# Attention scores and their transposes on two 64-row halves of TensorE

## The chip, the cores and the metric

One core of a Trainium2 chip runs the whole program. The time is device microseconds (us) of one execution. The kernel before takes 606.51 us as the median of three runs (605.8 to 607.09). One more execution was profiled; it took 606.01 us, and the profiler's span of it, from the first to the last instruction, is 604.1 us.

## The reference, cut to what matters

A transformer block with adaptive layer norm on x of shape 16 x 256 x 256 (16 batches, 256 tokens, 256 channels), 16 heads of depth 16, all in float32:

```python
h = adaln(x, cond, Wss1, bss1)                  # layer norm, scale and shift per batch
q, k, v = split(h @ Wqkv + bqkv)                # 16 heads, depth 16
scores = q @ k.T / sqrt(16) + attn_mask + attn_bias
scores = where(key_padding_mask, big_neg, scores)
w = softmax(scores)                             # 256 x 256 for each head
x = x + (w @ v) @ Wproj + bproj
h2 = adaln(x, cond, Wss2, bss2)
return x + gelu(h2 @ Wmlp1 + bmlp1) @ Wmlp2 + bmlp2
```

## The kernel before, in words

Every engine has its own program, written out by hand; semaphores join them. Nothing is scheduled by a planner, so each engine does its work in the order of the code.

Float32 products are made of fp32r pieces: each operand is split in a rounded part (hi) and a rest (lo), and `products` (L772 to L774) adds hi x hi, hi x lo and lo x hi. For the scores the three products are folded into one. The parts of q and k go to a scratch in DRAM (`save_parts`, L210) and come back stacked (`load_stack`, L224): rows 0 to 15 of the array hold q_hi and k_hi, rows 16 to 31 q_hi and k_lo, rows 32 to 47 q_lo and k_hi. The stack tile has 96 rows; rows 48 to 95 hold zeros, written once by GpSimd (L297). One matmul of 96 rows, 128 queries and 256 keys then gives a score tile (L815).

The attention of one batch is `batch(b)`, eight steps s of one head pair each; batches 2 to 13 run in a hardware loop, the others are written out. In step s TensorE (`batch`, L925 and on) does `scores` for the two query halves of pair s and `transpose_scores` for pair s-3 (L827), in turns of two matmuls and four transposes. Between them it does the other work of the step: q, k and v of the next batch (steps 0, 1, 2), `attend` (L841, softmax times v, on four 32-column parts of the array; steps 1, 3, 5, 7), transposes of the layer-normed x (L781), of the attention output (L853, L862), and the projection (step 7).

VectorE adds the bias to each score tile and takes the row maximum (`bias_and_max`, L598), four instructions a pair, each with a read of its accumulator, then the step's other work: layer norm (L489 to L502), the lo parts of q and k (L569), v (L581, L588), normalizing (L605, L608), the lo parts of h and of the attention output (L513, L613), the bias tile of the next batch (L563) and the first residual (L619). GpSimd subtracts the maximum (`shift_unit`, L288) and takes the power in the layer norm (L277). ScalarE takes the exponential of the transposed tiles (L382). SyncE issues nearly all DMAs.

What couples them around the change: PSUM has two banks for scores, two for transposes, two for `attend`, two for other jobs. `scores` of a unit (one query half of a pair) waits until VectorE has done the unit before last (`wait(pe, maxed, 2 * (n - 1))`). The four transposes of a unit wait for GpSimd's subtraction and for the exponential that last read their bank. The first scores of a batch half wait for the stack (`stack_loaded`).

After the attention the MLP runs (L772 to L774 with `gelu`), batch by batch, until the end.

## Time and profile before

| what | value |
|---|---|
| median of three runs | 606.51 us |
| profiled execution | 606.01 us |
| its span | 604.1 us |
| TensorE matmul busy | 575.1 us (95%) |
| TensorE weight load busy | 520.6 us (86%) |
| VectorE busy | 496.5 us (82%) |
| GpSimd busy | 353.4 us (59%) |
| ScalarE busy | 288.2 us (48%) |
| chain that ended last | PE 90%, DVE 5%, DMA 2% |

PE stands for TensorE, PEld for its weight loads, DVE for VectorE, ACT for ScalarE, POOL for GpSimd, SP for SyncE. A share over the whole span mixes three stretches: the start until the first scores at 38.56 us, the attention until about 404 us, and the MLP. The matmuls are pipelined, and a group's duration is longer than the distance from one start to the next; the distances are what adds up. The attention loop repeats with a period that can be read off two rows of an instruction that VectorE does once a batch.

### The profile page before, as it was taken

Reading aid. Unit: us, or ns where it says so; the run is one execution under the profiler, and the core shown is the slowest. Engines: PE = TensorE matmul, PEld = TensorE weight load, DVE = VectorE, ACT = ScalarE, POOL = GpSimd, SP = SyncE. Lnnn points to the kernel's source line nnn. Section 1 sums busy time; section 2 is a strip of 40 time slices with the busy share of each in tenths; the row PEclk is TensorE's granted clock in tenths of the full one; section 3 lists DMA queues with packets and bytes.
Section 4 is the critical chain, followed back from the end, with each engine's and each line's share of the span. In section 5 each row is a group of like instructions: output and inputs, shape, how many; then the busy total and the mean of one; then the engine's idle time right before and its main releaser. Section 6 shows DMA issues by size and latency. Waiting matters only on the chain.

```text
span 604.1 us, 16724 instructions
## 1 busy us (share of the span) xinstructions
PE 575.1 (95%) x5219; PEld 520.6 (86%) x5219; DVE 496.5 (82%) x1680; ACT 288.2 (48%) x570; POOL 353.4 (59%) x335
## 2 busy tenths in 40 slices
PE   1769999999999999999999999998999999999998
PEld 1758888888888888888888888787999999999998
DVE  7768999999999999999999999984665766676564
ACT  0415655656556556565565566565243234224330
POOL 5458888789789789788788788992112112111200
PEclk9978999999999999999999999999999999999999
DMA  8498977777786796797787786600000100000011
GB/s 300 148 126 141 153 115 122 140 94 141 139 102 131 140 111 122 139 109 134 128 112 141 109 126 125 81 19 1 18 17 17 35 17 17 32 20 17 17 36 35
DMA packets 56958, 56.29 MB, mean 93 GB/s; under 512 B 4420, under 2 KB 55784, under 8 KB 56936
## 3 DMA queue, kind: packets, MB, share of 16 engines
q1 hardware_dynamic: 56016, 54.54, 53.2%
q10 hardware_dynamic: 920, 1.47, 0.7%
q8 instruction: 12, 0.20, 0.2%
q14 instruction: 10, 0.08, 0.0%
HBM read 35.02 MB, written 20.97 MB: 93 GB/s over the span
## 4 chain that ended last, share of the span: by engine, by line
PE 90%; DVE 5%; DMA 2%; issue 2%; POOL 1%; ACT 0%; SPq 0%; DVEq 0%; POOLq 0%
PE trans_ps L827 18%; PE scores_ps L815 10%; PE attn_ps L841 10%; PE attn_ps L773 5%; PE attn_ps L772 5%; PE attn_ps L774 5%; PE job_y L772 3%; PE job_y L781 3%; PE scores_ps L772 3%; PE trans_ps L772 3%; PE job_x L772 3%; PE trans_ps L774 3%; PE scores_ps L774 3%; PE trans_ps L773 3%; PE scores_ps L773 3%; PE job_x L774 2%
## 5 line engine op out<-in xcount | busy, mean ns | idle before, releaser
L288 POOL TENSOR_TENSOR shifted<-shifted,row_max 128x512 f32<-128x512 f32 x256 | 272.7, 1090 | 65.2 <-DVE row_max L598 63.5
L598 DVE CUSTOM_DVE_ANT_0 shifted<-scores_ps,bias 128x256 f32<-128x256 f32 x512 | 185.9, 418 | 16.4 <-PE scores_ps L815 14.4
L382 ACT ACTIVATE probs_t<-trans_ps 128x512 f32<-128x512 f32 x256 | 150.2, 598 | 89.5 <-PE trans_ps L827 84.0
L827 PE MATMUL trans_ps<-ident,shifted 128*128 128x128 f32 x1024 | 154.5, 273 | 0.0
L815 PE MATMUL scores_ps<-stack 96*128 96x256 f32 x512 | 121.6, 320 | 6.9 <-DMA stack<-qk_parts 4.3
L827 PEld LDWEIGHTS trans_ps<-ident,shifted 128*128 128x128 f32 x1024 | 119.5, 141 | 0.0
L359 ACT ACTIVATE hT<-job_y,mod 128x256 f32<-128x256 f32 x64 | 32.6, 560 | 126.0 <-PE job_y L781 110.6
L815 PEld LDWEIGHTS scores_ps<-stack 96*128 96x128 f32 x512 | 79.2, 195 | 12.1 <-issue 4.8
L277 POOL TENSOR_TENSOR ln_rs<-ln_ve,minus_half 128x2 f32<-128x2 f32 x32 | 22.4, 700 | 112.5 <-DVE ln_ve L495 112.4
L841 PE MATMUL attn_ps<-probs_t,v_ones 128*32 128x256 f32 x1024 | 68.5, 385 | 0.7 <-ACT probs_t L382 0.7
L772 PE MATMUL attn_ps<-w_hi,gelu_hi 128*128 128x256 f32 x240 | 68.6, 286 | 0.0
L773 PE MATMUL attn_ps<-w_lo,gelu_hi 128*128 128x256 f32 x240 | 67.5, 281 | 0.0
L774 PE MATMUL attn_ps<-w_hi,gelu_lo 128*128 128x256 f32 x240 | 67.4, 281 | 0.0
L841 PEld LDWEIGHTS attn_ps<-probs_t,v_ones 128*32 128x32 f32 x1024 | 26.7, 109 | 22.5 <-issue 10.5
L774 PEld LDWEIGHTS attn_ps<-w_hi,gelu_lo 128*128 128x128 f32 x240 | 45.3, 189 | 0.0
L772 PEld LDWEIGHTS attn_ps<-w_hi,gelu_hi 128*128 128x128 f32 x240 | 45.2, 189 | 0.0
L773 PEld LDWEIGHTS attn_ps<-w_lo,gelu_hi 128*128 128x128 f32 x240 | 45.2, 188 | 0.0
L738 DVE TENSOR_TENSOR result<-attn_ps,tokens 128x512 f32<-128x512 f32 x15 | 10.4, 692 | 41.7 <-PE attn_ps L774 41.7
L502 DVE TENSOR_SCALAR xhat<-tokens,ln_mv,ln_rs 128x256 f32 (+1 forms) x64 | 41.0, 682 | 3.4 <-POOL ln_rs L277 3.4
L666 DVE TENSOR_TENSOR gelu_lo<-shifted,gelu_hi 128x512 fp32r<-128x512 f32 x60 | 41.5, 692 | 2.0
L598 DVE DVE_READ_ACCUMULATOR2_ANT row_max<- 128x1 f32 x512 | 41.7, 81 | 0.0
L310 POOL TENSOR_TENSOR tokens<-tokens,b_row 128x512 f32 (+1 forms) x16 | 20.6, 1287 | 29.1 <-DVE xhat L502 29.1
(135 smaller groups left out, 1257.5 us busy)
## 6 DMA issues: line engine op xcount, KB each, us to landing
qk_parts<-qk SPq DMA_DIRECT2D x64, 256.0 KB, 2.3
stack<-qk_parts SPq DMA_DIRECT2D x128, 128.0 KB, 6.3
stack<-qk_parts SPq DMA_DIRECT2D x32, 256.0 KB, 4.5
tokens<-in_x_dram SPq DMA_DIRECT2D x16, 256.0 KB, 6.4
out_dram<-result SPq DMA_DIRECT2D x15, 256.0 KB, 2.1
probs_t<-in_L_cond_Wmlp_dram SPq DMA_DIRECT2D x1, 1024.0 KB, 9.1
result<-in_L_cond_Wmlp_dram SPq DMA_DIRECT2D x4, 256.0 KB, 6.7
shifted<-in_L_cond_Wqkv_dram SPq DMA_DIRECT2D x1, 768.0 KB, 6.6
```

Source lines behind the costliest of these rows:

```text
L288: pool.tensor_tensor(s, s, row_max[:, u, :].unsqueeze(2).to_broadcast([P, 2, S]), ALU.subtract).then_inc(shift_done, 1)
L359: act.activation(hT[:, t], job_y[:, t], ACT.Identity, scale=mod[:, 4 * layer + t, bass.ds(b, 1)], bias=mod[:, 4 * layer + CT + t, bass.ds( ...
L382: act.activation(probs_t[:, 2 * (p % 4) + kt], trans_ps[kt][:], ACT.Exp).then_inc(exp_done, 1)
L502: dve.tensor_scalar(xhat[:, t], tokens_of(b)[:, t], ln_mv[:, t, 0:1], ln_rs[:, t:t + 1], ALU.subtract, ALU.mult).then_inc(xhat_ready, 1)
L598: dve.tensor_tensor_reduce(out=shifted[:, u % 8, k], in0=scores_ps[qt][:, k], in1=bias[:, qt], scale=1.0, scalar=-FLT_MAX, op0=ALU.add, op ...
L666: dve.tensor_tensor(g_lo[:, part], gelu[:, part], g_hi[:, part].bitcast(F32), ALU.subtract).then_inc(gelu_split, 1)
L772: pe.matmul(out, l_hi, r_hi, start=(n == 0), stop=False)
L773: pe.matmul(out, l_hi, r_lo, start=False, stop=False)
L774: last = pe.matmul(out, l_lo, r_hi, start=False, stop=(n == len(terms) - 1))
L815: last = pe.matmul(scores_ps[qt][:, k], stack[:, h // HALF, 0, h % HALF, qt * P:(qt + 1) * P], stack[:, h // HALF, 1, h % HALF], start=Tru ...
L827: last = pe.transpose(trans_ps[kt][:, k, qt * P:(qt + 1) * P], shifted[:, 2 * (p % 4) + qt, k, kt * P:(kt + 1) * P], ident[:])
L841: last = pe.matmul(attn_ps[g // 2][32 * k:32 * k + 32, g % 2], v_ones[:, kt, h, :], probs_t[:, 2 * ((h // 2) % 4) + kt, h % 2], start=(kt ...
```

## The change

The stack of a head keeps 48 rows, and two heads lie one above the other, in rows 0 to 47 and 64 to 111 (names in the code: `half` 0 and 1). `scores` handles a head pair at once: for each query half it issues one matmul on rows 0 to 47 into one PSUM bank and one on rows 64 to 111 into another. A unit of VectorE is now one head with both query halves, not both heads with one query half. Three banks take the scores in turns (`SCORE_BANKS`), and `attend` has one bank where it had two. `transpose_scores` also handles a pair at once: each transpose of 128 rows becomes two, of rows 0 to 63 and rows 64 to 127, each with 128 stationary columns and 64 columns of the identity, into two different banks. ScalarE's exponential reads a bank that holds 64-row halves and writes with a stride of 128 columns.

The scratch in DRAM is laid out with the depth outermost, so that a load reads four heads of one depth as one run of 4 KB (before 1 KB). A batch is saved by 8 DMAs of 128 KB (before 4 of 256 KB) and loaded by 12 of 128 KB (before 2 of 256 KB and 8 of 128 KB); the bytes are the same. The columns of the q and k weights are reordered on VectorE when they are rounded and split: four instructions of 256 elements where there was one, each way. The zeros of rows 48 to 95 are not needed, and the memset of GpSimd is gone.

```diff
-    ROWS = 96
+    ROWS = 3 * D
+    SCORE_BANKS = (0, 1, 2, 0, 1, 2, 0, 1, 2, 0, 1, 2, 0, 1, 2, 0)
...
-    parts = nc.dram_tensor("qk_parts", (B, 2, 4, HALF, D, S), F32, kind="Internal").ap()
+    parts = nc.dram_tensor("qk_parts", (B, 2, 4, D, HALF, S), F32, kind="Internal").ap()
...
-        stack_mem = sb("stack", [P, 2, 2, HALF, S], F32R)
-        stack = stack_mem[0:ROWS]
+        stack = sb("stack", [P, 2, 2, HALF // 2, S], F32R)
...
-        scores_ps = [bank("scores_ps0"), bank("scores_ps1")]
+        scores_ps = [bank("scores_ps0"), bank("scores_ps1"), bank("scores_ps2")]
         trans_ps = [bank("trans_ps0"), bank("trans_ps1")]
-        attn_ps = [bank("attn_ps0"), bank("attn_ps1")]
+        attn_ps = bank("attn_ps")
...
-                sp.dma_start(parts[bass.ds(b, 1), j, x0:x0 + 2].rearrange("o x h d n -> (h d) (o x) n"),
-                             qk[:, x0:x0 + 2, j].bitcast(F32)).then_inc(parts_saved[j], 16)
+                for part in range(x0, x0 + 2):
+                    sp.dma_start(parts[bass.ds(b, 1), j, part].rearrange("o d h n -> (o h) d n"),
+                                 qk[:, part, j].bitcast(F32)).then_inc(parts_saved[j], 16)
...
+                    sp.wait_ge(parts_saved[t], 64 * b + 64)
                     sp.nop(nofuse=True)
                     if not first:
-                        sp.wait_ge(scores_ready, UNITS * (b - 1) + HALF * (j + 1))
+                        sp.wait_ge(scores_ready, UNITS * (b - 1) + HALF * (t + 1))
                     sp.nop(nofuse=True)
-                    for r, sides, x0, n in ((0, slice(0, 2), Q_HI, 2), (1, slice(0, 1), Q_HI, 1), (1, slice(1, 2), K_LO, 1),
-                                            (2, slice(0, 1), Q_LO, 1), (2, slice(1, 2), K_HI, 1)):
-                        src = parts[bass.ds(b, 1), j, x0:x0 + n].rearrange("o x h d n -> d (o x h) n")
-                        sp.dma_start(stack[r * D:(r + 1) * D, j, sides].rearrange("d s h n -> d (s h) n").bitcast(F32),
-                                     src).then_inc(stack_loaded[j], 16)
+                    for half in range(2):
+                        heads = slice(4 * half, 4 * half + 4)
+                        for r, sides in ((0, slice(Q_HI, K_HI + 1)), (1, slice(Q_HI, K_LO + 1, 2)), (2, slice(Q_LO, K_HI + 1, 2))):
+                            row = 64 * half + r * D
+                            src = parts[bass.ds(b, 1), t, sides, :, heads].rearrange("o x d m n -> d (o x) (m n)")
+                            sp.dma_start(stack[row:row + D, t].rearrange("d s m n -> d s (m n)").bitcast(F32),
+                                         src).then_inc(stack_loaded[t], 16)
...
-            pool.memset(stack.bitcast(F32), 0.0).then_inc(stack_zeroed, 1)
...
-            def exp_unit(b, p, kt):
-                n = UNITS * b + 2 * p + kt
-                act.wait_ge(transposed, n + 1)
-                if kt == 0:
+            def exp_unit(b, p, half):
+                act.wait_ge(transposed, PAIRS * b + p + 1)
+                if half == 0:
                     wait(act, attended, GROUPS * b + p // 2 - 1)
-                act.activation(probs_t[:, 2 * (p % 4) + kt], trans_ps[kt][:], ACT.Exp).then_inc(exp_done, 1)
+                pair = probs_t[:, 2 * (p % 4):2 * (p % 4) + 2].rearrange("p j t (q r) -> p (j t q) r", r=P)
+                act.activation(pair[:, :, 64 * half:64 * half + 64],
+                               trans_ps[half][:].rearrange("p j (t r) -> p (j t) r", r=64), ACT.Exp).then_inc(exp_done, 1)
...
-            dve.tensor_copy(wqkv_hi[:], wqkv_raw).then_inc(wqkv_rounded, 1)
...
+            def heads_apart(w, c, half):
+                return w[:, c, 0:2 * H].rearrange("p (t h m d) -> p t h m d", h=2, m=4, d=D)[:, :, half]
+            def heads_mixed(w, c, half):
+                return w[:, c, 0:2 * H].rearrange("p (t m h d) -> p t h m d", h=2, m=4, d=D)[:, :, half]
+            halves = [(c, half) for c in range(CT) for half in range(2)]
+            for part in halves:
+                dve.tensor_copy(heads_apart(wqkv_hi, *part), heads_mixed(wqkv_raw, *part)).then_inc(wqkv_rounded, 1)
+            dve.wait_ge(wqkv_rounded, 4)
+            for part in halves:
+                dve.tensor_tensor(heads_apart(wqkv_lo, *part), heads_mixed(wqkv_raw, *part),
+                                  heads_apart(wqkv_hi, *part).bitcast(F32), ALU.subtract).then_inc(wqkv_split, 1)
...
-                for k in range(2):
-                    dve.tensor_tensor_reduce(out=shifted[:, u % 8, k], in0=scores_ps[qt][:, k], in1=bias[:, qt],
+                for qt in range(TT):
+                    dve.tensor_tensor_reduce(out=shifted[:, u % 8, qt], in0=scores_ps[SCORE_BANKS[u]][:, qt], in1=bias[:, qt],
                                              scale=1.0, scalar=-FLT_MAX, op0=ALU.add, op1=ALU.max,
-                                             accum_out=row_max[:, u, k:k + 1]).then_inc(maxed, 1)
+                                             accum_out=row_max[:, u, qt:qt + 1]).then_inc(maxed, 1)
...
+            def last_in_bank(u):
+                return max(v for v in range(u - UNITS, u) if SCORE_BANKS[v % UNITS] == SCORE_BANKS[u])
+            def scores(b, p):
+                if p % 4 == 0:
+                    pe.wait_ge(stack_loaded[p // 4], 16 * 6 * (b + 1))
+                wait(pe, maxed, 2 * (UNITS * b + max(last_in_bank(2 * p), last_in_bank(2 * p + 1)) + 1))
+                pe.nop(nofuse=True)
+                for qt in range(TT):
+                    for half in range(2):
+                        rows = slice(64 * half, 64 * half + ROWS)
+                        last = pe.matmul(scores_ps[SCORE_BANKS[2 * p + half]][:, qt],
+                                         stack[rows, p // 4, 0, p % 4, qt * P:(qt + 1) * P], stack[rows, p // 4, 1, p % 4],
+                                         start=True, stop=True)
+                        if qt == TT - 1:
+                            last.then_inc(scores_ready, 1)
+            def transpose_scores(b, p):
+                n = UNITS * b + 2 * p
+                pe.wait_ge(shift_done, n + 2)
+                wait(pe, exp_done, n)
+                pe.nop(nofuse=True)
                 for k in range(2):
-                    h = 2 * p + k
-                    last = pe.matmul(scores_ps[qt][:, k], stack[:, h // HALF, 0, h % HALF, qt * P:(qt + 1) * P],
-                                     stack[:, h // HALF, 1, h % HALF],
-                                     start=True, stop=True)
-                last.then_inc(scores_ready, 1)
-            def transpose_scores(b, p, kt):
-                n = UNITS * b + 2 * p + kt
-                if kt == 0:
-                    pe.wait_ge(shift_done, n + 2)
-                wait(pe, exp_done, n - 1)
-                for k in range(2):
-                    for qt in range(TT):
-                        last = pe.transpose(trans_ps[kt][:, k, qt * P:(qt + 1) * P],
-                                            shifted[:, 2 * (p % 4) + qt, k, kt * P:(kt + 1) * P], ident[:])
+                    for kt in range(2):
+                        for qt in range(TT):
+                            for half in range(2):
+                                rows = slice(64 * half, 64 * half + 64)
+                                last = pe.transpose(trans_ps[half][:, k, (2 * kt + qt) * 64:(2 * kt + qt + 1) * 64],
+                                                    shifted[rows, 2 * (p % 4) + k, qt, kt * P:(kt + 1) * P], ident[rows, rows])
...
-                    wait(pe, attn_evacuated, 2 * b - 1 + g // 2)
+                    wait(pe, attn_evacuated, 2 * b + g // 2)
                 for kt in range(2):
                     for k in range(4):
                         h = 4 * g + k
-                        last = pe.matmul(attn_ps[g // 2][32 * k:32 * k + 32, g % 2], v_ones[:, kt, h, :],
-                                         probs_t[:, 2 * ((h // 2) % 4) + kt, h % 2], start=(kt == 0), stop=(kt == 1),
+                        last = pe.matmul(attn_ps[32 * k:32 * k + 32, g % 2], v_ones[:, kt, h, :],
...
-                    for half in range(2):
-                        if cur:
-                            scores(b, s, half)
-                        if s >= 3 and cur:
-                            transpose_scores(b, s - 3, half)
-                        if s < 3 and prev:
-                            transpose_scores(b - 1, s + 5, half)
+                    if cur:
+                        scores(b, s)
+                    if s >= 3 and cur:
+                        transpose_scores(b, s - 3)
+                    if s < 3 and prev:
+                        transpose_scores(b - 1, s + 5)
```

On TensorE, in the loop body for one batch, the stretch from step 1 to the end of its `attend`; before:

```order
L815 MATMUL scores_ps<-stack 128x256 [waits maxed]
L815 MATMUL scores_ps<-stack 128x256
L827 MATMUL trans_ps<-ident,shifted 128x128 [waits exp_done,shift_done]
L827 MATMUL trans_ps<-ident,shifted 128x128 x3
L815 MATMUL scores_ps<-stack 128x256 [waits maxed]
L815 MATMUL scores_ps<-stack 128x256
L827 MATMUL trans_ps<-ident,shifted 128x128 [waits exp_done]
L827 MATMUL trans_ps<-ident,shifted 128x128 x3
L841 MATMUL attn_ps<-probs_t,v_ones 32x256 [waits exp_done]
L841 MATMUL attn_ps<-probs_t,v_ones 32x256 x7
```

The same stretch after the change:

```order
L840 MATMUL scores_ps<-stack 128x256 [waits maxed]
L840 MATMUL scores_ps<-stack 128x256 x3
L856 MATMUL trans_ps<-ident,shifted 128x64 [waits shift_done,exp_done]
L856 MATMUL trans_ps<-ident,shifted 128x64 x15
L870 MATMUL attn_ps<-probs_t,v_ones 32x256 [waits exp_done]
L870 MATMUL attn_ps<-probs_t,v_ones 32x256 x7
```

Four score matmuls stand together and then sixteen transposes, where two and four took turns; what waits is the first of each group, for both heads.

On GpSimd at the start of the program, before:

```order
L277 TENSOR_TENSOR ln_rs<-ln_ve,minus_half 128x2 [waits ln_var_eps,half_ready]
L297 MEMSET stack 96x8192
L294 TENSOR_TENSOR w_lo<-probs_t,w_hi 128x1024 [waits w_rounded]
L277 TENSOR_TENSOR ln_rs<-ln_ve,minus_half 128x2 [waits xhat_ready,ln_var_eps]
L294 TENSOR_TENSOR w_lo<-probs_t,w_hi 128x1024 [waits w_rounded]
```

And after:

```order
L279 TENSOR_TENSOR ln_rs<-ln_ve,minus_half 128x2 [waits ln_var_eps,half_ready]
L296 TENSOR_TENSOR w_lo<-probs_t,w_hi 128x1024 [waits w_rounded]
L279 TENSOR_TENSOR ln_rs<-ln_ve,minus_half 128x2 [waits xhat_ready,ln_var_eps]
L296 TENSOR_TENSOR w_lo<-probs_t,w_hi 128x1024 [waits w_rounded]
```

The memset that stood behind the first power is gone; the next instruction waits for weights.

On SyncE, the saves and loads of the first batch, before:

```order
L210 DMA qk_parts<-qk 128x2x256 [waits q_split]
L210 DMA qk_parts<-qk 128x2x256 [waits k_split]
L224 DMA stack<-qk_parts 16x16x256 [waits stack_zeroed,parts_saved0]
L224 DMA stack<-qk_parts 16x8x256 x4
L224 DMA stack<-qk_parts 16x16x256 [waits parts_saved1]
L224 DMA stack<-qk_parts 16x8x256 x4
```

And after:

```order
L211 DMA qk_parts<-qk 8x16x256 [waits q_split]
L211 DMA qk_parts<-qk 8x16x256
L211 DMA qk_parts<-qk 8x16x256 [waits k_split]
L211 DMA qk_parts<-qk 8x16x256
L227 DMA stack<-qk_parts 16x2x1024 [waits parts_saved0]
L227 DMA stack<-qk_parts 16x2x1024 x5
L227 DMA stack<-qk_parts 16x2x1024 [waits parts_saved1]
L227 DMA stack<-qk_parts 16x2x1024 x5
```

Each save is issued in two, and each half of the stack is loaded by six DMAs where it was five.

## Rows read from the trace of the kernel before

**Rows 1.** The page: busy us, share of the span and instructions of each engine.

```profile
PE 575.1 (95%) x5219; PEld 520.6 (86%) x5219; DVE 496.5 (82%) x1680; ACT 288.2 (48%) x570; POOL 353.4 (59%) x335
```

**Rows 2.** Windows: length, busy us of PE, PEld, DVE, ACT, POOL, clock, DMA share.

```profile
58.28:358.35 300.07, 300.07 (x2901) 258.21 (x2901) 287.21 (x1118) 176.68 (x326) 247.79 (x236) 1.00 0.80 125
36.80:50.40 13.60, 10.63 (x43) 9.50 (x44) 7.61 (x36) 1.46 (x3) 8.23 (x9) 0.50 0.96 156
```

**Rows 3.** Timeline of VectorE over one batch: start us, us, instruction, idle before.

```profile
196.97 1.52 DVE L563 SCALAR_TENSOR_TENSOR bias<-pad_keys,base_bias 128x512 f32<-128x512 f32 x1
...
199.24 0.42 DVE L598 CUSTOM_DVE_ANT_0 shifted<-scores_ps,bias 128x256 f32<-128x256 f32 x1
...
199.59 0.42 DVE L598 CUSTOM_DVE_ANT_0 shifted<-scores_ps,bias 128x256 f32<-128x256 f32 x1
...
202.07 0.41 DVE L598 CUSTOM_DVE_ANT_0 shifted<-scores_ps,bias 128x256 f32<-128x256 f32 x1
...
204.82 0.42 DVE L598 CUSTOM_DVE_ANT_0 shifted<-scores_ps,bias 128x256 f32<-128x256 f32 x1 [0.51 <-PE scores_ps L815]
...
220.15 1.52 DVE L563 SCALAR_TENSOR_TENSOR bias<-pad_keys,base_bias 128x512 f32<-128x512 f32 x1
```

**Rows 4.** Waits of VectorE from 58 to 359 us: total, times, longest.

```profile
DVE shifted L598 <- PE scores_ps L815: 6.9, 13, 0.7
```

**Rows 5.** Waits of VectorE from 358.3 to 405 us.

```profile
DVE shifted L598 <- PE scores_ps L815: 1.3, 2, 0.7
```

**Rows 6.** Timeline of TensorE, from the last transposes of step 1 on.

```profile
201.14 0.60 PE L827 MATMUL trans_ps<-ident,shifted 128*128 128x128 f32 x4
201.68 1.07 PE L841 MATMUL attn_ps<-probs_t,v_ones 128*32 128x256 f32 x16
202.68 0.38 PE L772 MATMUL job_y<-hT_hi,wqkv_hi 128*128 128x256 f32 x1
202.90 0.28 PE L773 MATMUL job_y<-hT_lo,wqkv_hi 128*128 128x256 f32 x1
203.01 0.28 PE L774 MATMUL job_y<-hT_hi,wqkv_lo 128*128 128x256 f32 x1
```

**Rows 7.** Groups by line and shape: busy us, mean ns of one.

```profile
L827 PE MATMUL trans_ps<-ident,shifted 128*128 128x128 f32 x1024 | 154.5, 273 | 0.0
...
L841 PE MATMUL attn_ps<-probs_t,v_ones 128*32 128x256 f32 x1024 | 68.5, 385 | 0.7 <-ACT probs_t L382 0.7
...
L502 DVE TENSOR_SCALAR xhat<-tokens,ln_mv,ln_rs 128x256 f32 x48 | 23.1, 522 | 0.0
```

**Rows 8.** Timeline of all engines before the first scores.

```profile
5.77 6.92 POOL L297 MEMSET stack<- 96x8192 f32 x1
5.86 7.30 DVE L502 TENSOR_SCALAR xhat<-tokens,ln_mv,ln_rs 128x256 f32<-128x256 f32 x2 [0.90 <-POOL ln_rs L277]
...
6.81 0.48 SPq L196 DMA_DIRECT2D bias<-in_mask_SxS_ff_dram  x1
...
14.23 0.96 DVE L530 CAST wqkv_hi<-shifted 128x1536 fp32r<-128x1536 f32 x1
...
20.93 0.55 PE L772 MATMUL scores_ps<-hT_hi,wqkv_hi 128*128 128x256 f32 x1 [3.15 <-DVE hT_lo L513]
...
27.80 0.47 DVE L624 SCALAR_TENSOR_TENSOR qk<-trans_ps,bias_cols,qk 128x256 fp32r<-128x256 f32 x1
...
28.78 4.73 SPq L224 DMA_DIRECT2D stack<-qk_parts  x10
...
38.56 1.19 PE L815 MATMUL scores_ps<-stack 96*128 96x256 f32 x4 [4.28 <-DMA stack<-qk_parts]
```

**Rows 9.** DMA issues: times, KB each, median us from issue to landing.

```profile
shifted<-in_L_cond_Wqkv_dram SPq DMA_DIRECT2D x1, 768.0 KB, 6.6
...
bias<-in_mask_SxS_ff_dram SPq DMA_DIRECT2D x2, 128.0 KB, 10.5
```

**Rows 10.** Waits of VectorE from 39 to 58.3 us.

```profile
DVE shifted L598 <- PE scores_ps L815: 6.3, 5, 2.5
```

77 lines of the change are left out of this document (36 added, 41 removed).

## The prediction

> **What bounds the kernel now.** I read the page first. The matmul side of TensorE is busy 95% of the span, VectorE 82% [rows 1], which says only that TensorE is the first suspect. The windows say more. From 58.28 to 358.35 us, thirteen batches of the attention loop, TensorE is busy all 300.07 us at the full clock, but VectorE is busy 287.21 of them, GpSimd 247.79 [rows 2]. So two engines are nearly full, and what the loop can win is what VectorE still waits for. Its timeline gives the period: the bias instruction comes at 196.97 and again at 220.15, 23.18 us a batch, and in between VectorE has one wait worth naming, 0.51 us for scores at step 2, behind TensorE's heavy step 1 [rows 3]. Over the thirteen batches these waits add up to 6.9 us [rows 4]; batches 14 and 15 have 1.3 us more [rows 5]. That is nearly all that a faster TensorE can bring before 404 us. After it the MLP runs, which the change leaves alone.
>
> The start is a chain of its own. VectorE begins two layer-norm instructions at 5.86 and ends them 7.30 us later, right beside the 6.92 us memset of the stack on GpSimd [rows 8]. Elsewhere the same instruction takes 522 ns [rows 7]. Everything up to the first scores at 38.56 hangs on it: the first q products at 20.93, the last lo part of k at 27.80, the loads of the stack from 28.78 on, and the wait for them [rows 8].
>
> **The change part by part.** *Scores.* In a run of plain products a matmul of 256 columns starts 0.11 to 0.12 us after the one before (203.01 - 202.90, to two digits) [rows 6], and a score matmul streams as many columns, so I take 0.117. Four of them a pair cost 0.47 us. On two halves of the array, into two banks, two run beside each other: 0.23 us. The trace has no row-half matmuls. The nearest thing is `attend`, on four column parts: its 16 matmuls take 1.07 us together, and with 385 ns for one the starts lie (1.07 - 0.385) / 15 = 0.046 us apart [rows 6, 7], while each streams 256 columns, which alone take 0.11 us. So parts of this array do run beside each other. Bounds: 0.23 us saved per pair, or nothing.
>
> *Transposes.* Four take 0.60 us and one 273 ns, so one costs (0.60 - 0.273) / 3 = 0.109 us [rows 6, 7], and the eight of a pair 0.87 us. After the change there are sixteen, each with the same 128 stationary columns and 64 moving ones. If the moving columns set the 0.109 us, one half costs 0.055 and two go side by side: 8 x 0.055 = 0.44 us. If the weight load sets it, and loads of two halves overlap, it is 8 x 0.109 = 0.87 us, no gain. If nothing overlaps, it lies between 0.87 and 16 x 0.109 = 1.74 us. I take 0.44, as 128 moving columns take about as long here as 256 of fp32r, so the moving side looks slow and the load has room.
>
> The Trainium skill (TensorE: Matmul & The Clock Gate, "Wait — 56ns, not 53.3ns?") has a rule that speaks against many small matmuls: with decoding in software each matmul costs about 62 ns of the sequencer. By it the sixteen transposes would take 0.99 us, more than the eight before, and that is one of the rivals below. The 0.046 us between the starts of `attend` is shorter than that, so the trace doesn't bear it out.
>
> *Changes of the array's division.* Each change between whole-array, column and row work leaves a gap. `attend` shows both sides. The transposes before it start at 201.14 and their four times 0.109 end at 201.58; `attend` starts at 201.68, so 0.10 us goes in. Coming out, the second product starts 0.22 us after the first (202.90 - 202.68) where 0.117 is usual, and the first starts some 0.1 us after the last columns of `attend` have streamed: 0.2 us out [rows 6]. Now a batch has four visits, eight changes. Then scores and transposes are one row-half group in each step, and steps 0 to 5 and 7 have other work behind them: eighteen changes. Ten more at 0.15 to 0.2 us are 1.5 to 2.0 us a batch; I take 1.8. The Trainium skill (TensorEngine Tiling (Array Packing), "Key Properties") says that a change of tiling mode drains the engine; by that rule the ten gaps are certain, and the sum has them.
>
> Sum for TensorE per batch: 8 x (0.23 + 0.43) = 5.3 us less, 1.8 more, so 3.5 us less than 23.18, 19.7 us. It is then no longer the last; VectorE is. VectorE's instructions keep their number and shapes (256 elements from PSUM, four a pair), so its batch stays at 23.18 - 0.51 = 22.67 us. Does a new wait appear? Scores of pair 1 are released by the first unit of pair 0, two instructions of 0.35 us, so 0.70 us into VectorE's step 0. From there to the scores of pair 2 TensorE has 0.24 us of scores, 0.44 transposes, 0.9 `attend`, 12 x 0.117 = 1.4 k products, 0.5 of changes and 0.4 until the next scores are out, 3.9 us. VectorE needs them after the rest of its step 0 (202.07 - 199.24 - 0.70 = 2.13) and its step 1 (204.82 - 0.51 - 202.07 = 2.24), 4.4 us later [rows 3]: half a microsecond of room at the tightest place. I keep the whole 6.9 us but 0.3: 6.6 us, bounds 0 and 6.9. Exponentials and GpSimd's subtractions lie three steps ahead of their users and keep their lengths; one `attend` bank is free again at least a step before it is needed: nothing.
>
> *Batches 14 and 15 and the tail.* The 1.3 us of waits go; after the last scores three pairs of transposes save 3 x 0.43 us, of which the added changes take 0.8: 0.5 us.
>
> *Memset.* Without it the two instructions take 2 x 0.522 = 1.04 us: 6.26 us earlier for all that follows. What is late next: the mask, issued at 6.81 and landed 10.5 us later [rows 8, 9], 17.3 us, with VectorE wanting it at about 17.2: up to 1 us, I take 0.5. The q, k, v weights land 6.6 us after an issue in the first two microseconds [rows 9], just after the layer norm: nothing. Their reordering makes eight instructions of 256 elements. One lies between 0.16 us (a sixth of the 0.96 us cast [rows 8]) and 0.52 us, so the eight take 1.3 to 4.2 us where the old two took some 1.9; they lie while TensorE does the modulation products, where VectorE waits anyway: nothing, 1 us if that cover is too short. SyncE issues one more save before the loads and one more load in the first half, each 0.47 us (4.73 / 10 [rows 8]): 0.9 us. So the first scores come 6.3 - 0.5 - 0.9 = 4.9 us earlier.
>
> *Stack loads.* From the issue at 28.78 to the first scores 9.8 us pass [rows 8] for 768 KB. The bytes and the 16 destination rows of a DMA stay, the runs grow from 1 to 4 KB. No row shows such a load: bounds 0 and 5 us. VectorE waits 6.3 us in batch 0, 2.5 of them for the first scores [rows 10]; TensorE runs there at half clock for 13.6 us [rows 2], where shorter groups help. For both together I take 1.5 us, near the end without gain.
>
> Sum: 6.6 + 1.3 + 0.5 + 4.9 + 1.5 = 14.8 us. From the profiled 606.01 us that is 591.2; the median of the runs is 0.5 higher, so 591.7, and I say 591.5 us.
>
> **The rivals.** *Transposes don't get shorter* (weight loads or issue bound them): TensorE then wins 8 x 0.23 = 1.9 us and loses 1.8 to the changes, the loop keeps its 23.18 us, and only the start and batch 0 gain: 606.5 - 6.4 = 600. For it: sixteen loads of 128 columns; against it: the 0.046 us of `attend`. *Halves don't overlap, or the changes cost more*: scores 0.47, transposes 0.87, changes 1.8 us, so 25.0 us a batch on TensorE, 16 x 1.8 = 29 us lost and 6.4 won: 629 us, slower. It decides from a net 0.4 us a batch on (6.4 / 16). A clock that falls under the lighter load would end on the same side; the only half-clock stretch, 36.8 to 50.4, followed 4.28 us of idle TensorE [rows 2, 8], and the loop would have none that long. *Longer runs make the loads quick*: the first scores another 4 us earlier, no idle stretch to lower the clock, 2 us more in batch 0: 585.5.
>
> **How the numbers follow.** Forecast 0.58, quick loads 0.17, transposes no shorter 0.14, slower cases 0.11. The forecast's own range is 587 to 596: its terms with bounds of their own (new waits, mask, weights, loads) move it by some 4.5 us either way. The range for 8 in 10 takes in the quick loads and the unshortened transposes: 582 to 602. What a measurement can tell from no change is 0.2%, 1.2 us. Faster 0.86, within it 0.03, slower 0.11.
>
> **What would show it.** In the profile after: the layer-norm pair near 1 us and the first scores near 33.5; starts of transposes in one bank about 0.055 us apart; a period of 22.7 us with VectorE's waits for scores near zero, and TensorE with idle time behind VectorE's maxima. A period of 23.2 or more says that a step on TensorE was wrong; first scores before 31, that the loads were.

## The result and the profile after

| | before | after |
|---|---|---|
| median of six runs | 606.8 us | 602.3 us |
| lowest and highest | 605.8, 607.76 | 600.86, 604.6 |
| profiled execution | 606.01 us | 601.50 us |
| its span | 604.1 us | 599.7 us |

The ratio is 0.9928, with an interval of 0.9902 to 0.9954: faster by 4.5 us. The forecast was 591.5 us, 14.8 us of gain within 582 to 602. The sign came out, the size didn't: less than a third of the gain arrived, and the median lies just above the range.

The page of the changed kernel: the span, then busy us, share and instructions of each engine; the granted clock in 40 slices; shares of the chain that ended last; and the transposes as a group with their mean.

```profile
span 599.7 us, 19022 instructions
...
PE 533.6 (89%) x6243; PEld 462.7 (77%) x6243; DVE 494.6 (82%) x1687; ACT 278.9 (47%) x570; POOL 345.2 (58%) x334
...
PEclk9957999999999999999999999899999999999999
...
PE 38%; DVE 35%; issue 17%; DMA 5%; SPq 3%; DVEq 2%; ACT 0%
...
L856 PE MATMUL trans_ps<-ident,shifted 64*128 64x64 f32 x2048 | 88.6, 226 | 0.9 <-issue 0.7
```

Against [rows 1] TensorE has lost 41.5 us of busy time and VectorE 1.9. The chain was 90% TensorE and is now shared with VectorE. So the engine that was full has been relieved by nine times what the end shows. The clock row has a half-speed dip in its third slice, and a small one near the 26th.

**Where the 4.5 us come from.** The boundaries are the first scores, the bias tiles of batches 1 and 14, VectorE's last instruction on scores (402.93 and 398.84 us) and the last write of the result; each is one instruction in both records.

| stretch | before | after | difference | forecast |
|---|---|---|---|---|
| until the first scores | 38.56 | 33.73 | -4.83 | -4.9 |
| first scores to the bias tile of batch 1 | 19.72 | 21.80 | +2.08 | -1.5 |
| bias tile of batch 1 to that of batch 14 | 301.00 | 300.42 | -0.58 | -6.6 |
| bias tile of batch 14 to VectorE's last scores | 43.65 | 42.89 | -0.76 | -1.3 |
| VectorE's last scores to the last write | 199.02 | 198.71 | -0.31 | -0.5 |
| sum | | | -4.40 | -14.8 |

The start is as forecast in its sum. Its rows in the timeline of all engines:

```profile
5.84 0.74 DVE L507 TENSOR_SCALAR xhat<-tokens,ln_mv,ln_rs 128x256 f32<-128x256 f32 x2 [0.90 <-POOL ln_rs L279]
...
14.54 0.55 PE L790 MATMUL scores_ps<-hT_hi,wqkv_hi 128*128 128x256 f32 x1 [3.35 <-DVE hT_lo L518]
...
17.98 2.55 DVE L653 TENSOR_TENSOR base_bias<-bias,base_bias 128x512 f32<-128x512 f32 x1 [0.72 <-DMA bias<-in_mask_SxS_ff_dram]
...
22.48 0.47 DVE L642 SCALAR_TENSOR_TENSOR qk<-trans_ps,bias_cols,qk 128x256 fp32r<-128x256 f32 x1
...
24.88 7.54 SPq L227 DMA_DIRECT2D stack<-qk_parts  x12
...
33.73 0.80 PE L840 MATMUL scores_ps<-stack 48*128 48x256 f32 x4 [4.73 <-DMA stack<-qk_parts]
```

Without the memset the layer-norm pair takes 0.74 us, not 7.30 [rows 8]; the first q product comes 6.39 us earlier (20.93 - 14.54), and 1.56 of that is lost again until the scores. VectorE, which waits 0.72 us for the mask, comes to the last lo part of k 5.32 us earlier (27.80 - 22.48). The first load of the stack is issued only 3.90 us earlier (28.78 - 24.88), behind eight saves where there were four. From this issue to the first scores 8.85 us pass where 9.78 did, so the loads give 0.93 us back.

This start is less steady than the agreement suggests. In the profile of the first experiment below, whose program is the same up to here, the mask is in time and the first scores come at 32.24 us, 1.49 earlier.

In the loop TensorE is relieved, too. Its timeline from the end of step 0's v products on:

```profile
196.75 0.28 PE L792 MATMUL job_x<-hT_hi,wqkv_lo 128*128 128x256 f32 x1
197.48 0.51 PE L840 MATMUL scores_ps<-stack 48*128 48x256 f32 x4 [0.45 <-DVE row_max L616]
197.79 0.69 PE L856 MATMUL trans_ps<-ident,shifted 64*128 64x64 f32 x16
198.41 1.07 PE L870 MATMUL attn_ps<-probs_t,v_ones 128*32 128x256 f32 x16
199.41 0.38 PE L790 MATMUL job_y<-hT_hi,wqkv_hi 128*128 128x256 f32 x1
199.64 0.28 PE L791 MATMUL job_y<-hT_lo,wqkv_hi 128*128 128x256 f32 x1
```

Scores and transposes of a pair and `attend` fit between 197.48 and 199.41: 1.93 us. The four scores take 0.31 us until the transposes start, the sixteen transposes 0.62 with the change to `attend`. And TensorE now waits, as in its waits from 60 to 350 us (engine, line, what for: total, times, longest):

```profile
PE job_x L882 <- DVE v_next L601: 16.5, 13, 1.3
PE scores_ps L840 <- DVE row_max L616: 12.9, 20, 1.1
PE scores_ps L840 <- DMA stack<-qk_parts: 2.3, 4, 1.3
```

VectorE, on the other hand, has next to no wait for scores left in the same stretch:

```profile
DVE shifted L616 <- issue: 1.8, 11, 0.2
DVE shifted L616 <- PE scores_ps L840: 1.2, 2, 1.1
```

Of the 6.9 us in [rows 4] about 5 are gone. Yet the period, 23.18 us in [rows 3], is 23.10, from the bias instruction in VectorE's timeline (217.365 - 194.265 in the record's third digit):

```profile
194.26 1.52 DVE L583 SCALAR_TENSOR_TENSOR bias<-pad_keys,base_bias 128x512 f32<-128x512 f32 x1
...
217.37 1.52 DVE L583 SCALAR_TENSOR_TENSOR bias<-pad_keys,base_bias 128x512 f32<-128x512 f32 x1
```

So VectorE's own instructions have become longer. The view of one tile, `xhat`, shows which: the two layer-norm instructions of this batch with the shortest, median and longest duration in ns, first before, then after:

```profile
L502 DVE TENSOR_SCALAR xhat<-tokens,ln_mv,ln_rs x2: 403/638/873, 207.0 to 207.8; 128x256 f32 x2
```

```profile
L507 DVE TENSOR_SCALAR xhat<-tokens,ln_mv,ln_rs x2: 409/789/1169, 203.9 to 205.0; 128x256 f32 x2
```

The second keeps its 0.4 us, and the first grew from 873 to 1169 ns, 0.29 us a batch. Beside it, GpSimd after; the first and the last row are its subtraction, which is there sixteen times a batch:

```profile
201.23 1.04 POOL L290 TENSOR_TENSOR shifted<-shifted,row_max 128x512 f32<-128x512 f32 x1
202.23 0.70 POOL L279 TENSOR_TENSOR ln_rs<-ln_ve,minus_half 128x2 f32<-128x2 f32 x1
202.89 2.04 POOL L290 TENSOR_TENSOR shifted<-shifted,row_max 128x512 f32<-128x512 f32 x2
```

and VectorE at that place:

```profile
203.91 1.50 DVE L507 TENSOR_SCALAR xhat<-tokens,ln_mv,ln_rs 128x256 f32 x2
```

GpSimd works without a gap until 204.93 (202.89 + 2.04), and the first of the two `xhat` instructions, begun at 203.91, ends at 205.08. Before, the same instruction ended 0.15 us behind a subtraction as well: 10.90 against 10.75 us after the bias tile, now 10.82 against 10.67. VectorE comes to it 0.37 us earlier and is let go only 0.08 us earlier. That is the period's 0.08.

### The profile page after: what moved, and what is told of

It is laid out like the page before. It is cut to its first block, busy times and chain, and to the rows that moved or that the text cites. A ratio compares the mean times of both kernels' runs of the same rounds, so it can differ in the third digit from the quotient of the medians.

```text
span 599.7 us, 19022 instructions
## 1 busy us (share of the span) xinstructions
PE 533.6 (89%) x6243; PEld 462.7 (77%) x6243; DVE 494.6 (82%) x1687; ACT 278.9 (47%) x570; POOL 345.2 (58%) x334
## 4 chain that ended last, share of the span: by engine, by line
PE 38%; DVE 35%; issue 17%; DMA 5%; SPq 3%; DVEq 2%; ACT 0%
DVE shifted L616 20%; PE attn_ps L791 5%; PE attn_ps L790 5%; PE attn_ps L792 5%; DVE qk L589 3%; DVE row_max L616 3%; PE scores_ps L790 3%; PE scores_ps L791 3%; PE scores_ps L792 3%; PE trans_ps L790 3%; PE trans_ps L792 2%; PE trans_ps L791 2%; DMA bias<-in_mask_SxS_ff_dram 2%; DMA stack<-qk_parts 2%; DVE v_ones L608 2%
## 5 line engine op out<-in xcount | busy, mean ns | idle before, releaser
L386 ACT ACTIVATE probs_t<-trans_ps 128x512 f32<-128x512 f32 x256 | 139.0, 595 | 136.3 <-PE trans_ps L856 134.6
L840 PE MATMUL scores_ps<-stack 48*128 48x256 f32 x512 | 66.9, 337 | 30.2 <-DVE row_max L616 21.8
L856 PE MATMUL trans_ps<-ident,shifted 64*128 64x64 f32 x2048 | 88.6, 226 | 0.9 <-issue 0.7
L856 PEld LDWEIGHTS trans_ps<-ident,shifted 64*128 64x128 f32 x2048 | 81.6, 142 | 3.6 <-issue 1.7
L840 PEld LDWEIGHTS scores_ps<-stack 48*128 48x128 f32 x512 | 41.3, 192 | 51.9 <-issue 46.5
L870 PE MATMUL attn_ps<-probs_t,v_ones 128*32 128x256 f32 x1024 | 70.3, 393 | 1.2 <-ACT probs_t L386 1.2
L684 DVE TENSOR_TENSOR gelu_lo<-shifted,gelu_hi 128x512 fp32r<-128x512 f32 x60 | 41.5, 692 | 2.0
L507 DVE TENSOR_SCALAR xhat<-tokens,ln_mv,ln_rs 128x256 f32 (+1 forms) x64 | 36.4, 610 | 4.0 <-POOL ln_rs L279 4.0
```

Source lines behind the costliest of these rows:

```text
L386: act.activation(pair[:, :, 64 * half:64 * half + 64], trans_ps[half][:].rearrange("p j (t r) -> p (j t) r", r=64), ACT.Exp).then_inc(exp_ ...
L507: dve.tensor_scalar(xhat[:, t], tokens_of(b)[:, t], ln_mv[:, t, 0:1], ln_rs[:, t:t + 1], ALU.subtract, ALU.mult).then_inc(xhat_ready, 1)
L684: dve.tensor_tensor(g_lo[:, part], gelu[:, part], g_hi[:, part].bitcast(F32), ALU.subtract).then_inc(gelu_split, 1)
L840: last = pe.matmul(scores_ps[SCORE_BANKS[2 * p + half]][:, qt], stack[rows, p // 4, 0, p % 4, qt * P:(qt + 1) * P], stack[rows, p // 4, 1, ...
L856: last = pe.transpose(trans_ps[half][:, k, (2 * kt + qt) * 64:(2 * kt + qt + 1) * 64], shifted[rows, 2 * (p % 4) + k, qt, kt * P:(kt + 1) ...
L870: last = pe.matmul(attn_ps[32 * k:32 * k + 32, g % 2], v_ones[:, kt, h, :], probs_t[:, 2 * ((h // 2) % 4) + h % 2, kt], start=(kt == 0), s ...
```

## The experiments

**Theory 1.** The loop's gain stops at GpSimd: the first `xhat` can't end before the subtraction that runs beside it, and the power of the layer norm, 0.70 us, stands in the middle of GpSimd's gap-free train of subtractions, so it delays that end. **Theory 2.** The rest of the loop is TensorE's or the stack load's after all, and `xhat` grows because there is room. The power can be moved: behind the second subtraction of a batch (u = 1) GpSimd still has a gap.

```diff
-                    if u == 3 and not first:
+                    if u == 1 and not first:
                         rstd(b + 2)
```

> The changed kernel, with GpSimd's power of the layer norm (0.70 us) behind the second subtraction of a batch instead of the fourth. Theory 1 (GpSimd's train): in the changed kernel VectorE's first layer-norm instruction of step 2 starts at 9.65 us after the bias tile, but ends only at 10.82, when the subtraction that GpSimd started at 9.63 is over; GpSimd works without a gap from 5.96 to 10.67, and the power is in this train. Behind the second subtraction GpSimd idles from 5.18 to 5.96, so there the power is nearly free, the train ends about 0.35 us earlier, and the period falls from 23.10 to some 22.75 us: 14 batches x 0.35 = 4.9 us, 597.5 us. Theory 2 (TensorE still sets the period through the 0.17 us that VectorE waits for scores at step 2): the period stays at 23.1, the time at 602 us.

Measured: **597.69 us** (five runs, 596.66 to 598.81), ratio to before 0.9852 [0.9832, 0.9872]. The period is 22.81 (213.88 - 191.07), and `xhat` is back at its old value; here the tile's view over two batches, the timeline of the bias tile behind it:

```profile
L507 DVE TENSOR_SCALAR xhat<-tokens,ln_mv,ln_rs x4: 400/638/875, 200.7 to 224.3; 128x256 f32 x4
```

```profile
191.07 1.52 DVE L583 SCALAR_TENSOR_TENSOR bias<-pad_keys,base_bias 128x512 f32<-128x512 f32 x1
...
213.88 1.52 DVE L583 SCALAR_TENSOR_TENSOR bias<-pad_keys,base_bias 128x512 f32<-128x512 f32 x1
```

One instruction of 0.70 us, put two subtractions earlier on an engine that is busy 58% of the span, about doubles the gain of the change. Theory 1 holds: 0.29 us a batch come back, all that the first `xhat` had grown. From the bias tile of batch 1 to that of batch 14 the two profiles differ by 3.20 us (300.42 and 297.22). The rest of the medians' 4.6 us isn't the loop's: in the profiles the start gives 1.49 us and what follows batch 14's bias tile takes 1.4 back.

The Trainium skill (SBUF — State Buffer, "SBUF: two separate sides") describes such a wait: VectorE and GpSimd share one port pair under an exclusive lock, taken by a VectorE instruction in a two-port mode or (against a GpSimd instruction that reads SBUF) with two inputs in SBUF, and the second of the two engines to come is blocked until the first is done. The trace agrees with a block of this kind: `xhat` ends 0.15 us behind the subtraction, whether it takes 0.87 or 1.17 us.

The same edit in the kernel before tells whether the power was late there already, or became late by the change.

> The kernel before, with the same move of GpSimd's power. Theory 1: here VectorE reaches the layer norm at 10.02 us, behind its 0.51 us wait for scores, and GpSimd's train is held by the same late scores, so the move frees nothing: period 23.18 us, 606.5 us. Rival: the place of the power costs by itself, whatever TensorE does; then this kernel wins about 0.35 us a batch as well, 601.5 us.

Measured: 606.09 us (604.83 to 607.39), ratio 0.9994 [0.9981, 1.0006], period 23.19 (220.24 - 197.05). Nothing. VectorE's wait at step 2 is still 0.51 us and the first `xhat` still takes 0.87. GpSimd trades the power for a wait, and begins the subtractions at the same place as before, 8.7 us after the bias tile:

```profile
205.77 2.04 POOL L288 TENSOR_TENSOR shifted<-shifted,row_max 128x512 f32<-128x512 f32 x2 [0.64 <-DVE row_max L598]
```

It waits for VectorE's maxima, which come late because VectorE waited for scores. So the power's place costs 0.29 us a batch exactly from the moment on at which TensorE is relieved.

**Do the halves pay at all, and which of them?** The changed kernel with whole transposes again; the scores stay on halves, each head has a bank of its own for its transposes:

```diff
-                            for half in range(2):
-                                rows = slice(64 * half, 64 * half + 64)
-                                last = pe.transpose(trans_ps[half][:, k, (2 * kt + qt) * 64:(2 * kt + qt + 1) * 64],
-                                                    shifted[rows, 2 * (p % 4) + k, qt, kt * P:(kt + 1) * P], ident[rows, rows])
+                            last = pe.transpose(trans_ps[k][:, kt, qt * P:(qt + 1) * P],
+                                                shifted[:, 2 * (p % 4) + k, qt, kt * P:(kt + 1) * P], ident[:])
```

> The changed kernel with the transposes done whole again: eight of 128 x 128 a pair in place of sixteen halves, one PSUM bank for each head, exponentials without the stride; the scores stay paired on the row halves. Theory: the halves save (0.87 - 0.50) us a pair, 3.0 us a batch, and six changes of the array's division a batch, 1.2 us. TensorE, which had some 3 us to spare a batch, then needs about 24.3 us, more than VectorE's 23.1, and becomes the last again: 15 x 1.2 = 18 us slower than the changed kernel, about 620 us. Rival (the halved transposes bring nothing that counts): period 23.1 us, 602 us.

Measured: 622.12 us (620.7 to 625.75), ratio 1.0244 [1.0219, 1.0269], period 24.57 (229.23 - 204.66). VectorE's waits from 60 to 350 us:

```profile
DVE shifted L614 <- PE scores_ps L838: 22.2, 24, 1.8
```

and one pair on TensorE:

```profile
196.52 0.50 PE L838 MATMUL scores_ps<-stack 48*128 48x256 f32 x4
196.95 1.09 PE L852 MATMUL trans_ps<-ident,shifted 128*128 128x128 f32 x8
197.98 1.07 PE L866 MATMUL attn_ps<-probs_t,v_ones 128*32 128x256 f32 x16
```

The eight whole transposes take 1.03 us to `attend` where the sixteen halves took 0.62 (198.41 - 197.79): 0.41 us a pair. And the way from scores to transposes is 0.43 us where it was 0.31; the division of the array now changes there. Half scores alone make the kernel slower than before, and together with the halved transposes, in one division, they pay. Halved transposes with whole scores were not run.

**What a change of division costs.** The kernel before, its stack read on 48 rows instead of 96, without the memset: nothing else. Scores and transposes then have different divisions, and they take turns twice a pair.

```diff
-    ROWS = 96
+    ROWS = 48
...
-            pool.memset(stack.bitcast(F32), 0.0).then_inc(stack_zeroed, 1)
...
-            sp.wait_ge(stack_zeroed, 1)
```

> The kernel before with stacks of 48 rows: the zeros in rows 48 to 95 and their memset on GpSimd are gone, all else as before, so score matmuls stand alone on the lower row half and the transposes on the whole array. The memset's theory: the two layer-norm instructions at the start fall from 7.30 to about 0.75 us and the first scores come 5.5 to 6 us earlier than 38.56. The changes of the array's division: each score group is now entered and left with a change of 0.2 us (in the changed kernel two whole-to-half changes cost 0.10 us of gap and 0.10 us of a weight load that isn't hidden), 32 of them a batch where there were none, some 6 us on a TensorE that has no time to spare: period near 29 us and time near 680 us. If changes cost nothing when half of the rows are unused, the period stays at 23.2 and the time falls to 600.5 us.

Measured: **681.19 us** (677.07 to 681.7), ratio 1.1213 [1.1177, 1.1248]. The period is 28.38 (227.44 - 199.06), 5.19 us more; over the 32 additional changes of a batch that is 0.16 us each, in line with the 0.15 to 0.2 of the prediction. TensorE is busy all 290 us from 60 to 350, as it was before, so what it takes longer goes into the period. Its timeline shows the changes:

```profile
200.43 0.50 PE L813 MATMUL scores_ps<-stack 48*128 48x256 f32 x2
200.86 0.66 PE L825 MATMUL trans_ps<-ident,shifted 128*128 128x128 f32 x4
201.45 0.50 PE L813 MATMUL scores_ps<-stack 48*128 48x256 f32 x2
```

Two scores and four transposes, 1.02 us; alone, two scores are 0.23 and four transposes 0.44. The Trainium skill (TensorEngine Tiling (Array Packing), "Key Properties") says that a change of tiling mode drains the engine. The trace agrees that such a change costs time, and here a change of the row count alone does. The first scores come at 32.35 us, 6.2 earlier than before: that is the worth of the memset with the old list of DMAs. The changed kernel's 33.73 is 1.4 us later, but as its own start differs by as much from one execution to the next, the cost of its saves, loads and weights isn't shown by this.

**Batch 0.** The windows of the stretches at half clock (length; busy us of TensorE, its weight loads, VectorE, ScalarE and GpSimd; granted clock, DMA share and GB/s), after:

```profile
30.94:51.42 20.48, 14.45 (x120) 11.17 (x122) 12.02 (x54) 4.18 (x8) 12.99 (x13) 0.50 0.76 142
382.50:385.90 3.40, 3.40 (x42) 2.01 (x39) 2.71 (x15) 1.09 (x2) 2.62 (x4) 0.50 0.49 80
```

Before, TensorE's clock was at 0.50, the lower of its two levels (1.2 of 2.4 GHz), for 13.6 us [rows 2]; now it is for 20.48 us. In both kernels it fell while TensorE waited for the stack, 4.28 us [rows 8] and 4.73 us. VectorE's waits for scores from 33 to 60 us are 8.5 us, against 6.3 in [rows 10]:

```profile
DVE shifted L616 <- PE scores_ps L840: 8.5, 6, 3.0
```

To see what the clock alone is worth, TensorE gets 36 matmuls without use in that wait, before the first scores:

```diff
             q_tiles(1)
+            for _ in range(36):
+                pe.matmul(scores_ps[2][:, 1], wqkv_hi[:, 0, 0:P], hT_hi[:, 0], start=True, stop=True)
```

> The changed kernel, with 36 matmuls of 256 columns more on TensorE behind the first q products of batch 1, into a bank that nothing reads before it is written again, so that TensorE doesn't idle for 4.73 us while the first stack is loaded. Theory 3 (half clock): the changed kernel ran at half clock from 30.94 to 51.42 us, the kernel before from 36.75 to 50.4, and VectorE waited 8.5 us for scores in batch 0 (before 6.3). Without the idle stretch the clock stays up, the 2.5 us wait of step 2 (v products at half clock) and the 1.6 us wait of step 6 mostly go: 3 to 4 us, 598.5 us. Rival: the clock falls anyway, as TensorE has little to do in the first steps of batch 0; then at most 1 us, 602 us.

Measured: 601.79 us (600.23 to 602.42), ratio 0.9918 [0.99, 0.9937]. Batch 0 does what was expected: from the first scores to the bias tile of batch 1 it takes 16.87 us, not 21.80, 4.9 less, at full clock. But the median is only 0.5 us lower than the changed kernel's, within the spread of both, and the two profiled spans are equal, 599.7 us. The windows and TensorE's timeline show why:

```profile
29.10:52.80 23.70, 16.02 (x203) 12.88 (x204) 17.75 (x72) 7.66 (x15) 18.61 (x18) 1.00 0.84 146
52.90:56.30 3.40, 3.40 (x30) 3.28 (x26) 2.78 (x13) 1.09 (x2) 2.04 (x2) 0.50 1.04 139
90.50:93.80 3.30, 3.30 (x32) 2.68 (x33) 3.02 (x15) 0.25 (x1) 2.86 (x4) 0.50 0.46 149
```

```profile
52.49 0.50 PE L840 MATMUL scores_ps<-stack 48*128 48x256 f32 x4 [2.85 <-DMA stack<-qk_parts]
```

A batch 0 that is through sooner finds the stack of batch 1 not loaded: TensorE waits 2.85 us at 49.6, the clock falls behind it, and batch 1 takes 25.75 us where it took 22.65. Three more stretches of 3.4 us at half clock follow (at 90.5, 230.4 and 387.4 us; the last has its like in the changed kernel, at 382.5), and the batches that hold the first two take 0.5 and 1.3 us longer. In sum, 3.1 + 0.5 + 1.3, the 4.9 us are given back. So the expectation's mechanism was right for batch 0 and wrong for the program: the loads of the first batches bound it next.

How long the clock stays down is not explained. Of these runs, the ones with scores on 96 rows have 13.6 us at half clock in that stretch (before, and the last experiment below), the second experiment has 3.4 and 10.2. Those with scores on 48 rows mostly have more: after and the first experiment 20.5, the kernel before on 48 rows 3.4 and 20.5, that with whole transposes 23.9, that with loads on two queues (below) 20.5; only the one with two copies on ScalarE (below) has 10.2 and 3.4. The lighter transposes don't account for it, as the run with whole transposes has the longest stretch.

**VectorE next.** With the power moved, VectorE is the engine that sets the period. Two of its instructions can go to ScalarE, which is busy 47% of the span: the copy of v beside its ones (0.79 us) and the rounding of h (0.81 us), once a batch each.

```diff
+            def install_v_act(b):
+                act.wait_ge(v_evacuated, b + 1)
+                act.wait_ge(attended, GROUPS * b)
+                act.activation(v_ones[:, :, :, 0:D], v_next[:].rearrange("p t (h d) -> p t h d", d=D), ACT.Copy).then_inc(v_installed, 1)
+            def round_h_act(i):
+                act.wait_ge(h_modulated, 2 * i + 2)
+                act.activation(hT_hi[:], hT[:], ACT.Copy).then_inc(h_rounded, 1)
...
-                    if s == 3 and cur and qk:
-                        install_v(b)
...
-                        round_h(b + 2)
```

> The changed kernel with the earlier power on GpSimd, and with two copies moved from VectorE to ScalarE, which is idle half of the time: v into its place with the ones (0.80 us with its wait for GpSimd), and the rounding of h (0.80 us). If VectorE with GpSimd's train sets the period, it falls from 22.8 us by up to 1.6 us to 21.2: 14 x 1.6 = 22 us below 597.7, 576 us. Against it stands the load of the stack: its first half lands 0.4 us before the first scores of a batch need it, and follows the fourth pair's scores by some 8 us whatever VectorE does; if that holds, the period stops near 22.4 us and the time near 592 us, and TensorE waits for the stack.

Measured: **591.98 us** (590.74 to 592.45), ratio 0.9754 [0.9733, 0.9775]. This beats both kernels, by 14.8 and 10.3 us. In the loop the periods lie between 22.34 and 22.78 us, up to 0.5 less than the 22.81, for 1.6 us taken from VectorE. Beside the first experiment's profile the stretch from the bias tile of batch 1 to that of batch 14 is only 2.1 us shorter (295.12 and 297.22); batch 2 in it takes 25.94 us, with a wait for the stack of 1.8 us. More comes from batch 0: from the first scores to the bias tile of batch 1 it takes 17.90 us where it took 21.79, with 3.4 us of it at half clock and not 18.4. So of the 5.7 us below the first experiment a good part is the clock's, and no run shows that the copies are its reason.

What takes the place of VectorE's time, in the waits from 60 to 350 us:

```profile
DVE shifted L633 <- PE scores_ps L849: 13.1, 23, 1.3
DVE v_next L618 <- ACT v_ones L384: 5.6, 13, 0.4
```

```profile
PE job_x L891 <- DVE v_next L618: 9.9, 13, 0.8
PE scores_ps L849 <- DVE row_max L633: 9.1, 16, 0.7
PE scores_ps L849 <- DMA stack<-qk_parts: 5.5, 9, 1.8
```

Three engines wait for each other now, and the loads are among what they wait for, 5.5 us where it was 2.3. The twelve loads are issued one behind the other on SyncE, in 7.08 us from 204.85 on.

Is it this one queue that makes them late? The same kernel with the three loads of the upper rows issued from ScalarE's queue:

```diff
-                    for half in range(2):
+                    for half in range(2 if first else 1):
...
+                    if s == 4 and nxt:
+                        load_upper(b + 1, 0)
...
+                    if s == 7 and nxt:
+                        load_upper(b + 1, 1)
```

> The kernel with the earlier power and the two copies on ScalarE, and in the loop the three loads of a stack half that go to rows 64 to 111 issued from ScalarE's queue instead of SyncE's. In that kernel each load of 128 KB to 16 rows takes 0.93 us, one after the other, and the first half of a stack lands as the scores want it; period 22.35 to 22.7 us. If one queue's order is what makes them follow each other, lower and upper rows load side by side, the first half lands some 2 us earlier, and the period falls below 22 us: about 586 us, less some microseconds for six issues of 0.5 us a batch on ScalarE. If the 16 DMA engines are the limit, the loads only share them and the time stays at 592 us or is worse.

Measured: 594.26 us (591.32 to 594.49), ratio 0.9771 [0.9747, 0.9796]: no gain. The loop takes 294.7 us from the bias tile of batch 1 to that of batch 14, where it took 295.1. The medians differ by 2.3 us, but batch 0 alone differs by 3.9 in the profiles (21.80 and 17.90), as its long stretch at half clock is back. In the record of one batch the six loads of the first half land 0.7 to 1.3 us apart, where it was 0.9 each, and the last lands 7.98 us after the first was issued, where it was 7.59.

So it isn't the order of one queue that holds them. What is left are the transfers themselves; no run changed those alone. TensorE waits less for them (1.4 us) and gets other waits: `PE trans_ps <- issue` has 7.7 us in 16. Which part of the distance to VectorE's own time is the loads' and which the ring of waits between three engines these two runs don't separate, and it stays open.

Last, is the 14.8 us of this version the change's, or would the kernel before have had it from the same edits?

> The kernel before with the same two edits that took the changed kernel from 602 to 592 us: the earlier power on GpSimd and the two copies on ScalarE. If the change's worth is the room that it makes on TensorE, this kernel can't use VectorE's 1.6 us: its TensorE has 22.6 to 23.1 us of work a batch, so the period falls from 23.18 to 22.9 at best and the time to 602 to 606 us. If VectorE alone decides, it gains as much as the changed kernel did, 10 us, and ends at 596 us.

Measured: 612.21 us (610.93 to 613.17), ratio 1.0085 [1.0061, 1.0108], slower than before, which neither expectation had. The period is 23.66 (223.97 - 200.31). The waits of VectorE, and ScalarE's timeline where the longest of them ends:

```profile
DVE v_next L598 <- ACT v_ones L380: 15.4, 12, 1.3
DVE shifted L615 <- PE scores_ps L824: 14.3, 24, 0.7
```

```profile
213.03 0.60 ACT L396 ACTIVATE attn_t<-attn_ps 128x512 f32<-128x512 f32 x1 [0.52 <-PE attn_ps L850]
213.53 0.62 ACT L380 ACTIVATE v_ones<-v_next 128x512 f32<-128x512 f32 x1
```

In ScalarE's program the copy of v stands behind the evacuation of `attend`'s bank, which waits for TensorE; VectorE waits 1.29 us for the copy, where the changed kernel with the same edits has 0.4. On the kernel before these edits lose 5.5 us (612.21 - 606.7, the median of before measured beside it), on the changed one they win 10.3. So the edits pay only behind the change. That this is because of the room on TensorE, which is busy 285.6 of 290 us in the one and 264.4 in the other, fits the rows; the two kernels also differ in `attend`'s banks and in what ScalarE does, and no run takes these apart.

## Why the prediction missed

**The start** (4.9 us forecast, 4.83 measured) came out, the memset's part by its mechanism and the rest in part by luck. The layer-norm pair took 0.74 us where the prediction put 1.04, the mask wait 0.72 where it put 0.5. One more save and one more load were put at 0.9 us; the saves cost 1.4, and the loads, whose twelve issues took SyncE about 0.63 us each and not 0.47, still brought the scores 0.9 us sooner after the first issue. Another execution had the first scores 1.5 us earlier.

**TensorE's terms** came out in kind and nearly in size. Starts of transposes in one bank are 0.06 us apart (0.055 forecast); a pair's four scores take 0.31 us until the transposes start (0.23 forecast), as the second two start 0.2 us behind the first two; a change of division costs 0.16 us on average in the run on 48 rows (0.15 to 0.2). From 60 to 350 us TensorE is busy 257.08 us of 290, which is 20.5 us of a period; 19.7 were forecast. Sixteen transposes take 0.69 us from first start to last end with 0.226 for one, so (0.69 - 0.226) / 15 = 0.031 us between starts. The Trainium skill (TensorE: Matmul & The Clock Gate, "Wait — 56ns, not 53.3ns?") gives about 62 ns of the sequencer for each matmul where decoding is done in software; the prediction weighed that as a rival, and the 0.031 us rule it out as what sets the pace here. The rival that transposes don't get shorter had 600 us, close to the measured time, and is wrong all the same: its mechanism didn't happen. A near number doesn't confirm a theory.

**The loop: the step that failed** (6.6 us forecast, 0.58 measured) is "its batch stays at 23.18 - 0.51 = 22.67 us", said of VectorE, with nothing put for GpSimd. Its subtractions did keep their length (1.09 us both times), but VectorE's batch didn't. The wait did shrink, from 0.51 to 0.12 us. But a duration in VectorE's timeline had been read as work when part of it was waiting: the first `xhat` took 873 ns and the second 403. The trace before held this. The mean of one in the loop, (873 + 403) / 2 = 638 ns, stood against the 522 of the whole program [rows 7], and the GpSimd busy share of the loop, 247.79 of 300.07 us [rows 2], was quoted and then not used. What TensorE gave back, 0.39 us, went into this instruction up to 0.29, and 0.08 us reached the period. Over the thirteen batches 6 us are missing, and the first experiment brings 3.2 of them back by moving one instruction. The period of 23.10 us is just short of the 23.2 from which on the prediction would have blamed a step on TensorE, and it is VectorE's.

**Batch 0** (1.5 us of gain forecast, 2.08 of loss measured). The step "where shorter groups help" assumed the same stretch at half clock. It grew by 6.8 us, and what the clock costs there is measured: 4.9 us. The size of the stretch was taken for a property of the start; it isn't, and I can't say what sets it. Nor would a full clock have saved the prediction: the run with the 36 extra matmuls shows that the stack load of batch 1 takes the gain.

**Batches 14 and 15** (1.3 us forecast, 0.76 measured). VectorE's waits from 355 to 404 us:

```profile
DVE tokens L637 <- PE job_y L792: 1.5, 1, 1.5
DVE shifted L616 <- PE scores_ps L840: 0.7, 1, 0.7
```

The waits for scores fell from 1.3 [rows 5] to 0.7, and a wait for the projection of 1.5 us is new. Before it, TensorE stood 2.17 us behind VectorE's maxima and lost its clock for 3.4 us (the second of the windows above). The two lie side by side in the last batch; no run takes them apart.

**The tail** gave 0.31 us, 0.5 forecast.

**The range** reached up to the cases of a TensorE that gains nothing, and had no case in which TensorE gains and VectorE can't use it. That was the rival to be missed: not "does the relief happen", but "what is next in the queue of the engine that is relieved".

## What to carry to other kernels

When a wait of a nearly full engine is to go, look in its timeline for instructions of one shape that take different times in different places: the longer ones wait for something inside, here for another engine's instruction, and they grow when the engine comes to them earlier. List those beside the waits, since they take what the waits give. Parts of the array pay only if neighbours in the program share the same division; each change costs some 0.16 to 0.2 us, so that one of two edits alone can be slower than none.

## What the hardware showed that I had not expected

- A layer-norm instruction of VectorE (400 ns alone) takes 873, 875 or 1169 ns beside GpSimd's subtraction, and 633 in the kernel before on 48 rows, where it starts later; it ends 0.15 us behind the subtraction in all of them.
- Reading the stack on 48 rows of the array instead of 96, with the same matmuls in the same order, costs 75 us of 606.
- A batch 0 that is 4.9 us quicker is paid back by the clock and the loads in batches 1, 2 and 8. Single runs of the changed kernel spread over 3.7 us (600.86 to 604.6) where those before spread over 2, and those with the lower mean clock are the longer ones: 0.983 at 600.86 us, 0.963 at 604.6.
